# Graph network and experts on one core: a shorter loop for crowded edges on VectorE, and cell keys split and turned two places sooner

### What does this kernel compute?

```python
def mlp(h):
    return relu(h @ w1 + b1) @ w2 + b2

# x: 6250 nodes x 256; src, dst: 100,000 edges, sorted by dst
row, col = src, dst                      # edge_index = stack([src, dst])
n = layernorm(x)
agg = segment_sum(mlp(n[col]), row, num_segments=6250)
x = x + mlp(n + agg)
# then a mixture of experts on layernorm(x): one routing over all nodes picks
# 2 of 8 experts, each gelu(h @ W1 + b1) @ W2 + b2; weighted sum, layer norm, residual
x = x + ffn(layernorm(x))
```

### Which lines change?

In the loop for crowded edges VectorE handled each of two node tiles of a pair with instructions of its own, and let each wait for the one before; now one instruction subtracts the pair's first node and compares, one adds both tiles' sums, and the waits stand once per chunk of edges. That makes about 110 instructions where there were 450. The keys of quads 3 to 6 are fetched one gather group sooner, and split, turned and taken two places sooner (`SOONER = 2`); quad 2 stays.

```diff
--- before.py
+++ after.py
@@ -124,6 +124,7 @@
 
 
 PRE = 9
+SOONER = 2
 PRE_CHUNKS = 4
 ROOMS_FREE = 2
 ROOT_AFTER = 5
@@ -545,11 +546,11 @@
 
         def cells_due(k, ahead):
 
-            return [quad for quad in range(2, QUADS) if quad_start(quad) - ahead == k]
+            return [quad for quad in range(2, QUADS) if quad_start(quad) - ahead - SOONER * (quad > 2) == k]
 
         def fetched_after(g):
 
-            return [quad for quad in range(2, QUADS) if (quad_start(quad) - PRE) // 2 - 9 == g]
+            return [quad for quad in range(2, QUADS) if (quad_start(quad) - PRE - SOONER * (quad > 2)) // 2 - 9 == g]
 
         rows_until, on_slot = [], [0] * RING
         for r in range(ROUNDS):
@@ -1981,24 +1982,19 @@
                     ins.then_inc(s_xb, 1)
 
             def add_chunk(chunk):
-                def one(ins):
-                    ins.then_inc(g_own, 1)
-                    taken(e, g_own)
-
                 taken(e, g_load, 32)
                 e.tensor_copy(g_ki[0:EDGE_ROWS, 0:1], g_key[0:EDGE_ROWS, 1:2]).then_inc(g_idx, 1)
+                e.tensor_copy(g_lo[0:EDGE_ROWS, 0:1], g_key[0:EDGE_ROWS, 0:1]).then_inc(g_own, 1)
+                taken(e, g_own)
                 for pair in PAIRS:
-                    one(e.tensor_scalar(g_lo[0:EDGE_ROWS, 0:1], g_key[0:EDGE_ROWS, 0:1], float(-pair * P), None, ALU.add))
-                    one(e.tensor_scalar(g_lo[0:EDGE_ROWS, 1:2], g_lo[0:EDGE_ROWS, 0:1], float(-P), None, ALU.add))
-                    one(e.tensor_scalar(g_onehot[0:EDGE_ROWS, 0, :], iota16[0:EDGE_ROWS, 0:P], g_lo[0:EDGE_ROWS, 0:1],
-                                        None, ALU.is_equal))
-                    e.tensor_scalar(g_onehot[0:EDGE_ROWS, 1, :], iota16[0:EDGE_ROWS, 0:P], g_lo[0:EDGE_ROWS, 1:2],
-                                    None, ALU.is_equal).then_inc(g_hot, 1)
+                    n = min(CHUNK, TILES - pair)
+                    e.tensor_scalar(g_onehot[0:EDGE_ROWS, 0:CHUNK, :].rearrange("p a b -> p (a b)"), iota16[0:EDGE_ROWS, :],
+                                    g_lo[0:EDGE_ROWS, 0:1], float(-pair * P), ALU.subtract, ALU.is_equal).then_inc(g_hot, 1)
                     taken(e, g_sum)
-                    for h in range(min(CHUNK, TILES - pair)):
-                        extra = XT[:, pair + h, :, :].rearrange("p a b -> p (a b)")
-                        one(e.scalar_tensor_tensor(out=extra, in0=bank[6][:, h * D:(h + 1) * D], scalar=scales[:, 1:2],
-                                                   in1=extra, op0=ALU.mult, op1=ALU.add))
+                    extra = XT[:, pair:pair + n, :, :].rearrange("p t a b -> p (t a b)")
+                    e.scalar_tensor_tensor(out=extra, in0=bank[6][:, 0:n * D], scalar=scales[:, 1:2], in1=extra,
+                                           op0=ALU.mult, op1=ALU.add).then_inc(g_own, 1)
+                taken(e, g_own, len(PAIRS))
                 e.memset(g_lo[:, 0:1], 0.0).then_inc(g_done, 1)
 
             def zb_loaded():
```

### Where does the old version spend its time?

One profiled execution on the slowest core, in us unless ns is written; L12 is line 12 of the kernel. 1 busy time (PEld: TensorE's weight loads), 2 busy tenths in 40 slices (PEclk: granted clock), 3 DMA queues, 4 the chain that ended last, 5 costly groups with the idle time before them and its releaser, 6 DMA issues.

```text
span 1007.8 us, 15925 instructions
## 1 busy us (share of the span) xinstructions
PE 922.2 (92%) x5067; PEld 547.1 (54%) x5067; DVE 783.4 (78%) x2245; ACT 568.9 (56%) x1143; POOL 611.0 (61%) x635
## 2 busy tenths in 40 slices
PE   4899995779999999899999999999479999999996
PEld 2455552335555555455555555555255667766675
DVE  7889996985777767756776876875778888889995
ACT  6899972434455355254455454454377676566661
POOL 2112115767777777777777777777106677576774
PEclk8899897999999999999999999999789999999999
DMA  9877876434333334334333434333120000100001
GB/s 304 122 119 170 137 182 198 130 77 114 121 104 112 100 121 117 98 102 130 109 97 113 122 97 124 106 97 100 33 94 6 22 22 22 43 22 21 22 22 63
DMA packets 61740, 98.66 MB, mean 98 GB/s; under 512 B 9014, under 2 KB 47399, under 8 KB 61655
## 3 DMA queue, kind: packets, MB, share of 16 engines
q0 software_dynamic: 26640, 61.37, 25.2%
q1 hardware_dynamic: 34426, 35.31, 10.9%
q10 hardware_dynamic: 588, 0.93, 0.3%
HBM read 77.79 MB, written 19.78 MB: 97 GB/s over the span
## 4 chain that ended last, share of the span: by engine, by line
PE 68%; DVE 14%; ACT 8%; issue 4%; POOL 3%; DMA 2%; SPq 0%; DVEq 0%; ACTq 0%; POOLq 0%
PE bank L1343 25%; PE bank L1491 12%; PE bank L1477 11%; PE bank L1333 7%; PE bank L1324 6%; PE bank L1363 3%; POOL G L818 2%; ACT XT L968 1%; PE bank L1218 1%; PE bank L1373 1%; ACT XT L942 1%; PE bank L1233 1%; DVE XT L1559 1%; DVE G L1926 1%; ACT XT L932 1%
## 5 line engine op out<-in xcount | busy, mean ns | idle before, releaser
L883 POOL DMA_INDIRECT G<-table,edge_row x355 | 355.6, 1002 | 115.1 <-issue 106.9
L1343 PE MATMUL bank<-G,MHL 128*128 128x512 f16 x1372 | 355.4, 382 | 0.2 <-DVE XT L1955 0.2
L1028 ACT ACTIVATE G<-bank 128x512 f16<-128x512 f32 x343 | 203.9, 597 | 217.0 <-PE bank L1333 216.7
L1343 PEld LDWEIGHTS bank<-G,MHL 128*128 128x128 f16 x1372 | 133.2, 97 | 97.2 <-issue 3.3
L1333 PE MATMUL bank<-G 128*128 128x256 f16 x686 | 135.8, 279 | 11.2 <-DVE G L1926 11.0
L1926 DVE TENSOR_TENSOR G<-iota_two,in_cell 128x512 f16<-128x512 f16 x343 | 143.6, 419 | 0.0
L1924 DVE TENSOR_TENSOR G<-iota_two,in_cell 128x256 f16<-128x256 f16 x343 | 99.5, 290 | 46.5 <-PE bank L1333 21.6
L1491 PE MATMUL bank<-MHL 128*128 128x256 f16 (+1 forms) x1176 | 130.6, 273 | 0.5 <-DVE MHL L2043 0.3
L1491 PEld LDWEIGHTS bank<-MHL 128*128 128x128 f16 (+1 forms) x1176 | 115.2, 98 | 16.7 <-DVE MHL L2043 0.7
L1333 PEld LDWEIGHTS bank<-G 128*128 128x128 f16 x686 | 66.8, 99 | 94.1 <-DVE G L1926 17.2
L1477 PE MATMUL bank<-G,MHL 128*128 128x512 f16 x528 | 115.9, 379 | 1.9 <-ACT G L1100 1.9
(11 more groups left out here) (345 smaller groups left out, 1239.9 us busy)
## 6 DMA issues: line engine op xcount, KB each, us to landing
X<-in_L_gnn_b POOLq DMA_DIRECT2D x12, 512.0 KB, 9.5
zb_table<-G SPq DMA_DIRECT2D x12, 512.0 KB, 3.0
table<-MHL SPq DMA_DIRECT2D x12, 512.0 KB, 4.1
XT<-zb_table SPq DMA_DIRECT2D x12, 512.0 KB, 4.0
G<-table,edge_row POOLq DMA_INDIRECT x355
out<-G SPq DMA_DIRECT2D x11, 512.0 KB, 2.9
X<-in_x SPq DMA_DIRECT2D x2, 1536.0 KB, 14.8
X<-in_x SPq DMA_DIRECT2D x2, 1024.0 KB, 10.7
```

What stands on the lines that cost most here:

```text
L883: e.indirect_dma_start(rows[g % RING][:, j, :], None, table, bass.IndirectOffsetOnAxis(ap=edge_row[:, at:at + 1], axis=0),).then_inc(s_row ...
L1028: e.activation(blocks[c % ARING].rearrange("p a b -> p (a b)")[:, 0:n], bank[3 + c % 2][:, 0:n], ACT.Copy).then_inc(s_ev, 1)
L1343: ins = e.matmul(bank[1 + m][:, :], MHL[:, t, h * D + m * P:h * D + (m + 1) * P], blocks[c % ARING].rearrange("p a b -> p (a b)"), start=( ...
```

### How long did it take before?

| | before |
|---|---|
| median time | 1011.94 us |
| profiled execution's own time | 1009.55 us |
| its span | 1007.8 us |
| TensorE matmul busy | 922.2 us (92%) |
| VectorE busy | 783.4 us (78%) |
| ScalarE busy | 568.9 us (56%) |
| GpSimd busy | 611.0 us (61%) |
| mean granted TensorE clock | 0.967 |

### What was predicted before the run?

The prediction took TensorE, busy 477.26 of 492 us from 228 to 720 us, to bound that stage. It summed 1011.9 - 2.5 - 3.7 = 1005.7 us, rounded to 1006, range 1001.5 to 1011.

### Faster or slower?

Change in run time: -0.38%.

The changed kernel takes 1007.37 us (median of 6 runs, 1006.52 to 1008.48) against 1011.97 us before (6 runs, 1009.54 to 1012.66): ratio 0.9962, 95% interval 0.9951 to 0.9974, so faster by 4.6 us, with 2.6 to 5.0 us inside the interval.

What follows compares the result with a forecast made beforehand.

Steps and rivals of the forecast that it cites:

- two terms: 2.5 us from fewer instructions stepped over by VectorE at the branch, and 3.7 us from turning quads 4 to 6 sooner.
- The branch: VectorE's step over the loop for crowded edges: gap from 4.97 to about 2.5 us with 340 fewer instructions, 2.5 us won.
- The forecast's path from there on: GpSimd idles 5.59 us until VectorE's first merge; its key fetches then set the pace up to the first gather.
- the wait of 7.80 us: Behind the branch, TensorE was said to wait 7.80 us for what follows VectorE's next instruction.
- The doubt that shortening the loop might change nothing: At VectorE's branch: the fetch after it may cost the same whatever its distance.
- The turns that met a round's turn: Quads 4, 5 and 6 turned where a round's sum is turned: 4.7 us of TensorE waits, avoided two places sooner.
- The fear that the sooner split would push VectorE's one-hots behind: TensorE already waits 11.0 us for them; with the 4.7 us merely moved and 3 us added, time would be 1015.
- 3.7 us counted of the 4.7: TensorE's three waits for VectorE's take of cell keys: 3.7 us won, as VectorE gives part back elsewhere.
- nothing for GpSimd: Sooner key fetches only shift the same work on GpSimd, busy 368.13 of 492 us, so nothing is counted.
- The fetches one group sooner: Key fetches one gather group sooner on GpSimd: a shift of the same work, counted as nothing.

### Why the time fell by 4.6 us and not by more

The prediction had the right direction and about the right time (1006 us forecast, 1007.37 us measured), but one of its two terms was far too large, and the other came near by two errors that partly cancel. It forecast 2.5 + 3.7 = 6.2 us; the traces show 2.0 and 0.6 to 1.2. That the measured 4.6 us lie as near to 6.2 as they do is partly luck, as 1.4 to 2.0 us of them have no known cause.

**What set the measured outcome.** The shorter loop brings the first gathered sum 2.0 us sooner (70.0 to 68.0 us after VectorE writes the flag that decides the branch, called the decision below). The sooner keys took 4.7 us of waits off TensorE, but only 0.6 us of that reached the last of the 21 additions that end the rounds of gathered rows (464.9 us from the first of them with the short loop alone, 464.3 with both) and 1.2 us reached TensorE's product for the routing of the experts behind them (496.9 to 495.7 us from the first gathered sum), since GpSimd, which gathers these rows and fetches the keys, had only 2.3 us of slack in a stream of 490.8, and the earlier place of its key fetches cost part of that. With the 2.0 us this makes 2.6 to 3.2 us shown by the traces, inside the timed interval of 2.6 to 5.0 us, at its lower end; the rest of the median's 4.6 us is assigned to no cause, and the six runs of the kernel before lie 3.1 us apart. Timed alone, each of the two parts gave a ratio of 0.9989, some 1.1 us, with intervals that reach 1. That GpSimd held back the sooner keys is shown by leaving out 59 of its 355 gathers in both kernels: the sooner keys then shortened the same 21 rounds by 8.5 us.

**The branch: near in size, and the reason only in part.** The forecast was that VectorE's gap would shrink from 4.97 to about 2.5 us and that all behind would move by 2.5 us. The gap shrank further, to 1.41 us, and less arrived, 2.0 us. What limits it now is TensorE, which steps over a loop of its own of 200 matrix products with their weight loads, and stood still for 5.77 us, though the keys lay ready, split, 1.5 us before it began to turn them. With TensorE's loop cut to 25 products the turn of the keys began 1.1 us sooner after the decision, and the first gathered sum another 1.5 us sooner, 66.5 us after it. The forecast's path from there on held: GpSimd's idle time fell from 5.59 to 3.28 us, and its next key fetch came 2.0 us sooner after the decision. The forecast read the wait of 7.80 us as VectorE's alone; a wait is put down to what ended last, and hid TensorE's own gap of nearly six. The doubt that shortening the loop might change nothing did not come true: with the old loop put back it was 4.76 us again.

VectorE's gap was 4.97 us with 450 instructions to step over and 1.41 us with 110; the other traces have 4.76 and 5.91 us with the long loop, and 1.39 to 1.81 with the short one. The Trainium skill, in "Runtime: NRT & Kernel Launch", section "Instruction fetch mechanics", says that instructions are fetched in sequence in blocks of 256, and that a taken branch whose target is outside the current window of two blocks waits until the target's block is fetched. VectorE's two gaps agree with that rule in direction, as a jump over 450 leaves such a window more easily than one over 110; they don't test it, as no trace shows where in its blocks the branch stands. The same section gives TensorE a store of 2048 instructions. TensorE's gap of 5.77 us, which fell to at most 4.68 with the shorter loop, shows that its jump wasn't free in spite of that; whether a fetch took the time is not shown.

**The turns that met a round's turn: right that they cost, and that they no longer meet.** Before, TensorE waited three times, 4.7 us in total and 3.6 us the longest, for VectorE to take the cell keys before it could turn a round's sum, as both fell into one place, and after the change never. What is more, the sooner keys are worth more than these waits: with 59 of 355 gathers left out in both kernels, so that GpSimd is out of the way, they shorten the 21 rounds by 8.5 us (464.6 to 456.1). Of these, 5.1 us lie in the round with the longest of the three waits (27.43 to 22.30 us), and 2.8 in two rounds in which TensorE had not waited for a take. The fear that the sooner split would push VectorE's one-hots behind did not come true: TensorE's waits for them were 11.0 us before and 11.1 after.

**The step that failed: 3.7 us counted of the 4.7, and nothing for GpSimd.** The forecast took 1.0 us off the 4.7 for VectorE and none for GpSimd, whose 368.13 busy us of 492 it read as slack. That is no slack: between two of its indirect DMAs lie 0.30 us each, 106.9 us before the gathers and 6.1 us before the key fetches, in which it waits for nobody. With them the stream was 488.5 us of 490.8 us before the change. What arrived of the 3.7 us was 0.6 us at the end of the rounds and 1.2 at the routing product. As soon as TensorE no longer lost its waits it ran into that stream: TensorE's waits for gathered rows rose from 1.7 to 6.2 us, with this one the longest, in the changed kernel's timeline:

```profile
477.96 1.62 PE L1325 MATMUL bank<-G 128*128 128x512 f16 x6 [3.24 <-DMA G<-table,edge_row]
```

It shows in the rounds too: the round with the longest of the three waits became 5.4 us shorter (27.71 to 22.34 us), and two rounds later 3.7 us were given back (22.91 to 26.60), of which 3.2 us vanish when GpSimd has fewer gathers (23.40). The share that the chain of waits gives to GpSimd went from 3% to 37%, and back to 3% with the gathers left out.

**The fetches one group sooner: counted as nothing, and not nothing.** With the fetches left where they were and all else changed, two of the rounds were 1.4 us shorter each, the last 0.85 us longer, and all 21 together 1.9 us shorter, so that the sooner keys were worth 2.5 us there instead of 0.6; measured up to the routing product, the difference is 0.9 us. So a good part of what was missing went to the place of the fetches, in a stream that had 2.3 us to spare. It is not the limit, as 2.5 us are still far from the 8.5 that the sooner keys are worth with the 59 gathers left out. This rests on one trace of each kernel; the timed runs (0.9981 of before, 0.9967 to 0.9994) do not show this gain.

### What carries over to other kernels?

Before counting on a wait that a change removes, add up the stream of each other engine that works through the same stage, with the fixed time between its instructions and not its busy share alone, and take the smallest slack as the likely bound of the gain: here 2.3 us of slack, and 0.6 to 2.5 us won. A wait that the profile puts down to one engine can hide a gap of the waiting engine itself; it shows only once the other is faster. In this kernel a loop that is stepped over cost more where it was longer, on VectorE and on TensorE, so look at the way of each engine over it, and not only at that of the engine with the longest loop.

### What did the runs show of the hardware that was not expected?

The time that passes at a branch whose loop is not entered: 4.76 to 5.91 us on VectorE in three traces with 450 instructions to step over, 1.39 to 1.81 us in five with 110, and on TensorE 5.59 to 5.77 us in four traces with 200 products and their loads, at most 4.68 us with 25. An indirect DMA of this kernel holds GpSimd for 0.95 us in the median (1.00 in the mean), and another 0.30 us pass before the next, so that 355 of them hold it for 462.5 us (355.6 + 106.9), though its busy share reads 75% of the window (368.13 of 492 us).
